# Delta stage: order of the Q, K and V projections and convolutions within a pair of heads

**Profile.** How to read it: one execution, slowest core, us unless ns; L and a number is a source line. 1 busy time by engine, 2 the same in 40 slices (tenths; PEclk the granted TensorE clock), 3 DMA queues, 4 the chain that set the end, 5 groups by cost and what they waited for, 6 DMA issues and landing times. The chain is left out here.

```text
span 1063.1 us, 16414 instructions; the slowest of 8 cores (1056.6 to 1063.1 us)
## 1 busy us (share of the span) xinstructions
PE 897.5 (84%) x4919; PEld 709.5 (67%) x4919; DVE 578.8 (54%) x1302; ACT 568.6 (53%) x1262; POOL 527.5 (50%) x765
## 2 busy tenths in 40 slices
PE   4865999999869999856887988979889798889768
PEld 2324777777546777524776877868778688779646
DVE  3343455455425444565677675767757677555211
ACT  2834444444335555356484765747667485654332
POOL 0101444444204666414777675876757677677100
PEclk8967999999959999986899999989999899899758
DMA  6002246111011000043100101001010101000000
GB/s 186 13 0 75 88 159 193 40 40 41 1 32 40 1 1 1 0 113 100 45 4 19 47 20 57 21 7 50 21 56 21 53 4 31 1 11 2 1 0 11
DMA packets 16746, 42.70 MB, mean 40 GB/s; under 512 B 4066, under 2 KB 7266, under 8 KB 15730
## 3 DMA queue, kind: packets, MB, share of 16 engines
q1 hardware_dynamic: 16660, 41.65, 12.6%
HBM read 41.35 MB, written 0.29 MB: 39 GB/s over the span
## 5 line engine op out<-in xcount | busy, mean ns | idle before, releaser
L1973 POOL TENSOR_TENSOR dl_kq<-dl_kq,dl_dec 128x256 f32<-128x256 f32 x112 | 79.9, 713 | 113.8 <-PE dl_k L1445 113.8
L1445 PE MATMUL dl_k<-dl_kq,dl_ks 128*128 128x128 f32 (+1 forms) x896 | 111.7, 278 | 2.6 <-POOL dl_ks L1976 1.6
L1445 PEld LDWEIGHTS dl_k<-dl_kq,dl_ks 128*128 128x128 f32 x896 | 107.2, 194 | 3.9 <-issue 2.2
L1410 PE MATMUL dl_a<-XN_part,dl_w_part 128*128 128x512 f32 (+2 forms) x384 | 85.6, 362 | 19.5 <-DVE XN L1782 13.8
L756 POOL TENSOR_TENSOR att_prob<-att_prob,att_inv 128x128 f32<-128x128 f32 (+1 forms) x64 | 46.0, 719 | 80.6 <-DVE att_inv L780 79.0
L1976 POOL TENSOR_TENSOR dl_ks<-dl_ks,dl_dec 128x256 f32<-128x256 f32 x112 | 85.6, 764 | 0.0
L1859 DVE TENSOR_TENSOR dl_tm<-dl_tm,dl_t 128x256 f32<-128x256 f32 x112 | 46.5, 416 | 69.2 <-PE dl_t L1480 68.6
L1410 PEld LDWEIGHTS dl_a<-XN_part,dl_w_part 128*128 128x128 f32 x384 | 60.7, 197 | 31.7 <-DVE XN L1782 17.4
L568 PE MATMUL att_lin<-XN_part,att_qk_part 128*128 128x512 f32 x192 | 61.0, 456 | 10.1 <-ACT att_qk_part L661 10.1
L1045 POOL TENSOR_TENSOR moe_up_part<-moe_up,moe_up_part 128x512 fp32r<-128x512 f32 x25 | 31.9, 1278 | 68.5 <-ACT moe_up_part L993 68.5
L1480 PE MATMUL dl_t<-dl_z,dl_ts 128*128 128x128 f32 x384 | 61.6, 304 | 1.8 <-ACT dl_z L1687 1.8
(11 more groups left out here) (275 smaller groups left out, 2347.9 us busy)
## 6 DMA issues: line engine op xcount, KB each, us to landing
dw_proj<-in_delta_w SPq DMA_DIRECT2D x8, 1152.0 KB, 5.8
att_w<-in_attn_w SPq DMA_DIRECT2D x16, 512.0 KB, 4.0
moe_up<-in_ff_up SPq DMA_DIRECT2D x5, 1024.0 KB, 6.8
dl_beta<-beta_rows SPq DMA_DIRECT2D x16, 256.0 KB, 3.5
moe_down<-in_ff_down SPq DMA_DIRECT2D x5, 512.0 KB, 8.5
dw_out<-in_delta_w SPq DMA_DIRECT2D x8, 256.0 KB, 5.4
moe_up<-in_ff_up SPq DMA_DIRECT2D x1, 1280.0 KB, 8.2
memory_w<-in_l0w SPq DMA_DIRECT2D x1, 1024.0 KB, 9.9
```

Of the source, the lines that this page charges most:

```text
L1410: mm = nc.tensor.matmul(out[:, 0:width], w_parts[w][:, b, (KC * m + c) * P:(KC * m + c + 1) * P], rhs(x, c), start=n == 0, stop=n == len(p ...
L1445: mm = nc.tensor.matmul(bank_k[b][:, c * CH:c * CH + reads * HALF], ks[p][:, at], second, start=True, stop=True)
L1973: nc.gpsimd.tensor_tensor(halves_of(keys, 1), halves_of(keys, 1), bcast(d[:, :, 0], 2, half), ALU.mult).then_inc(b_kd.sem, 1)
```

**Starting point.**

| what | value |
|---|---|
| median of 3 runs | 1065.53 us (1063.8 to 1065.56) |
| the profiled execution's own time | 1065.04 us |
| its span, slowest core | 1063.1 us (cores: 1056.6 to 1063.1) |
| TensorE matmul busy | 897.5 us, 84% |
| VectorE / ScalarE / GpSimd busy | 578.8 / 568.6 / 527.5 us |
| granted TensorE clock by core, mean | 0.917 to 0.926 of full speed |
| TensorE busy, 780 to 820 us (in the delta stage) | 38.60 of 40 us |
| from the first gate projection of one pair to the next's | 618.97 to 683.28 us, so 64.3 us |

**Reference program.**

```python
q = _short_conv(x @ Wq, conv_q)      # causal, 4 taps, then silu
k = _short_conv(x @ Wk, conv_k)
v = _short_conv(x @ Wv, conv_v)
q, k = _l2norm(q), _l2norm(k)
beta = jax.nn.sigmoid(x @ Wb)
g = -jnp.exp(A_log) * jax.nn.softplus(x @ Wf1 @ Wf2 + dt_bias)
def step(S, inp):
    q_t, k_t, v_t, ge_t, b_t = inp   # ge = exp(g)
    S = S * ge_t[..., None]
    upd = (v_t - einsum(k_t, S)) * b_t[..., None]
    S = S + einsum(k_t, upd)
    return S, einsum(q_t, S) * scale
gate_o = x @ Wg + bg
out = (rmsnorm(o) * silu(gate_o)) @ Wo
```

**Modification.** Before, a pair projected Q, K and V in this order, each followed by its convolution, then the decay (G), the norms of Q and K, V's transposes, and the gate. Now it is K, Q, decay, norm of K, norm of Q, V, gate. V's convolution lies in step 6; its silu and transposes are done by new functions `late`, called with the pair before, in steps 1 to 3 of the next pair's time. The places of nearly all pieces of A are new, and so is the order of A, B and C within a step on each engine. V's weights are split a pair later.

```diff
-EARLY = (D_Q, D_K, D_V, D_F2)
+EARLY = (D_Q, D_K, D_F2)
...
-    (Q0, K0, V0, G0, QS0, KS0, VT0, GT0) = range(0, 16, 2)
-    LIN = ((0, 0), (0, 1), (0, 2), (1, 0), (1, 1), (2, 0), (2, 1), (3, 0), (4, 0), (4, 1), (5, 0), (6, 0), (7, 0), (7, 1), (8, 0), (8, 1))
-    TAKE = ((0, 0), (0, 1), (0, 2), (1, 0), (1, 1), (2, 0), (2, 2), (3, 0), (4, 1), (4, 2), (5, 1), (6, 1), (7, 0), (7, 1), (8, 0), (8, 1))
-    SILU = ((1, 0), (1, 1), (1, 2), (2, 1), (2, 2), (3, 1))
-    SOFT = ((4, 0), (5, 2))
-    DECAY = ((7, 0), (7, 1))
-    LOGS_NEXT = (3, 2)
-    CONV = ((0, 1), (0, 2), (1, 0), (1, 2), (2, 1), (3, 0))
-    SUM = ((4, 2), (6, 0))
-    NORM_Q, NORM_K = ((6, 0), (6, 1)), ((6, 2), (7, 2))
-    SQUARE = ((2, 0), (2, 1), (3, 0), (3, 1))
-    TIMES_BETA = ((7, 2), (8, 1))
-    SPLIT_HIGH = {(1, 2): D_G, (6, 0): D_Q, (6, 2): D_K, (7, 2): D_V, (8, 0): D_F2}
-    SPLIT_LOW_POOL = {(3, 2): D_G, (8, 0): D_Q, (8, 2): D_F2}
-    SPLIT_LOW_DVE = {(8, 0): D_K, (8, 2): D_V}
+    (K0, Q0, G0, KS0, QS0, V0, GT0) = range(0, 14, 2)
+    LIN = ((0, 0), (0, 1), (1, 0), (1, 2), (3, 1), (3, 2), (4, 0), (4, 1), (4, 2), (5, 0), (5, 1), (6, 0), (8, 0), (8, 2))
+    TURN = ((2, 2), (3, 0))
+    SILU = ((0, 1), (1, 2), (2, 0), (2, 2))
+    SILU_V = ((1, 0), (1, 1))
+    SOFT = ((3, 1), (4, 1))
+    DECAY = ((6, 0), (8, 2))
+    LOGS_NEXT = (2, 2)
+    CONV = ((0, 1), (0, 2), (1, 1), (2, 0), (6, 1), (6, 2))
+    SUM = ((4, 1), (5, 0))
+    NORM_K, NORM_Q = ((4, 1), (8, 0)), ((7, 2), (8, 0))
+    SQUARE = ((1, 0), (3, 1), (3, 2), (4, 2))
+    TIMES_BETA = ((6, 1), (7, 0))
+    SPLIT_HIGH = {(2, 0): D_V, (2, 2): D_G, (6, 1): D_K, (7, 0): D_Q, (7, 2): D_F2}
+    SPLIT_LOW_POOL = {(3, 1): D_G, (7, 1): D_Q, (8, 0): D_F2}
+    SPLIT_LOW_DVE = {(3, 1): D_V, (8, 0): D_K}
...
+                        if part[0] == "A" and late is not None and 1 <= i <= PAIRS:
+                            late(i - 1, s, k)
...
@@ PE
-                if e >= G0 + PB:
-                    pe.wait_ge(*a_took.at(i, e - 1))
-                elif e >= PB:
-                    pe.wait_ge(*a_conv.at(i, TAPS * (e - 1)))
-                else:
-                    pe.wait_ge(*a_took.at(i - 1, 15 + e))
+                if e0 == K0:
+                    pe.wait_ge(*a_took.at(i - 1, GT0 + b + 1))
+                elif e0 == Q0:
+                    pe.wait_ge(*a_conv.at(i, TAPS * (K0 + b + 1)))
+                elif e0 == G0:
+                    pe.wait_ge(*a_conv.at(i, TAPS * (Q0 + b + 1)))
+                    pe.wait_ge(*a_vtook.at(i - 1, b + 1))
+                elif e0 == GT0:
+                    pe.wait_ge(*a_conv.at(i, TAPS * (2 * PB + b + 1)))
+                else:
+                    pe.wait_ge(*a_took.at(i, e - PB + 1))
...
+            def late(i, s, k):
+                if (s, k) in TURN:
+                    b = TURN.index((s, k))
+                    if i + 1 < PAIRS:
+                        pe.wait_ge(*a_conv.at(i + 1, TAPS * (Q0 + b + 1)))
+                    pe.wait_ge(*a_took.at(i))
+                    pe.wait_ge(*a_silu_v.at(i, b + 1))
+                    for c in range(NC_):
+                        mm = nc.tensor.transpose(bank_a[b][:, c * P:(c + 1) * P], vc[:, b, c * P:(c + 1) * P], eye)
+                    mm.then_inc(a_turned.sem, 1)
...
@@ PE, ACT, DVE, POOL
-            turns("B0 C0 A0 B1 C1 A1 B2 C2 A2", A, Bp, Cp)
+            turns("A0 B0 C0 A1 B1 C1 A2 B2 C2", A, Bp, Cp, late=late)
...
-            turns("B0 C0 A0 B1 C1 A1 B2 C2 A2", A, Bp, Cp, close=logs_next)
+            turns("B0 C0 A0 B1 C1 A1 C2 A2 B2", A, Bp, Cp, late=late, close=logs_next)
...
-            turns("C0 B0 A0 B1 C1 A1 B2 C2 A2", A, Bp, Cp)
+            turns("B0 C0 A0 C1 A1 B1 B2 A2 C2", A, Bp, Cp)
...
-            turns("B0 C0 A0 B1 C1 A1 B2 C2 A2", A, Bp, Cp)
+            turns("B0 A0 C0 A1 C1 B1 C2 A2 B2", A, Bp, Cp)
```

More of the change, by code:

```diff
@@ L1206, in delta_stage @@
     QT0 = HALF_T - QPAD
-    (Q0, K0, V0, G0, QS0, KS0, VT0, GT0) = range(0, 16, 2)
-    LIN = ((0, 0), (0, 1), (0, 2), (1, 0), (1, 1), (2, 0), (2, 1), (3, 0), (4, 0), (4, 1), (5, 0), (6, 0), (7, 0), (7, 1), (8, 0), (8, 1))
-    TAKE = ((0, 0), (0, 1), (0, 2), (1, 0), (1, 1), (2, 0), (2, 2), (3, 0), (4, 1), (4, 2), (5, 1), (6, 1), (7, 0), (7, 1), (8, 0), (8, 1))
-    SILU = ((1, 0), (1, 1), (1, 2), (2, 1), (2, 2), (3, 1))
-    SOFT = ((4, 0), (5, 2))
-    DECAY = ((7, 0), (7, 1))
-    LOGS_NEXT = (3, 2)
-    CONV = ((0, 1), (0, 2), (1, 0), (1, 2), (2, 1), (3, 0))
-    SUM = ((4, 2), (6, 0))
-    NORM_Q, NORM_K = ((6, 0), (6, 1)), ((6, 2), (7, 2))
-    SQUARE = ((2, 0), (2, 1), (3, 0), (3, 1))
-    TIMES_BETA = ((7, 2), (8, 1))
-    SPLIT_HIGH = {(1, 2): D_G, (6, 0): D_Q, (6, 2): D_K, (7, 2): D_V, (8, 0): D_F2}
-    SPLIT_LOW_POOL = {(3, 2): D_G, (8, 0): D_Q, (8, 2): D_F2}
-    SPLIT_LOW_DVE = {(8, 0): D_K, (8, 2): D_V}
-    FREE_AFTER = {D_Q: K0, D_K: V0, D_V: G0, D_F2: QS0, D_G: GT0 + PB}
+    (K0, Q0, G0, KS0, QS0, V0, GT0) = range(0, 14, 2)
+    ITEMS = GT0 + PB
+    LIN = ((0, 0), (0, 1), (1, 0), (1, 2), (3, 1), (3, 2), (4, 0), (4, 1), (4, 2), (5, 0), (5, 1), (6, 0), (8, 0), (8, 2))
[13 more added lines that the diff above has]
+    SPLIT_LOW_DVE = {(3, 1): D_V, (8, 0): D_K}
+    FREE_AFTER = {D_K: K0 + PB, D_Q: Q0 + PB, D_F2: G0 + PB, D_V: V0 + PB, D_G: GT0 + PB}
     with ExitStack() as ctx:
@@ L1275, in delta_stage @@
         bank_a, bank_k, bank_t, bank_c = ([pb(f"{n}{i}") for i in range(2)] for n in "aktc")
-        a_lin, b_kk, b_turned, b_zl, b_tl, c_turned, c_kt, c_rl, c_ul, c_ol, c_sl, c_nl, c_wl = tallies(
-            "pe", a_lin=16, b_kk=2 * (LEVELS + 1), b_turned=2 * (LEVELS - 1), b_zl=2 * LEVELS, b_tl=2 * (LEVELS - 1), c_turned=PB, c_kt=PB, c_rl=NC_ - 1, c_ul=NC_, c_ol=OC,
+        a_lin, a_turned, b_kk, b_turned, b_zl, b_tl, c_turned, c_kt, c_rl, c_ul, c_ol, c_sl, c_nl, c_wl = tallies(
+            "pe", a_lin=ITEMS, a_turned=PB, b_kk=2 * (LEVELS + 1), b_turned=2 * (LEVELS - 1), b_zl=2 * LEVELS, b_tl=2 * (LEVELS - 1), c_turned=PB, c_kt=PB, c_rl=NC_ - 1, c_ul=NC_, c_ol=OC,
             c_sl=NC_ - 1, c_nl=PB, c_wl=KC)
-        (a_took, a_silu, a_rs, a_abs, a_soft, a_ln, a_nega, a_dec, b_ts, b_zed, c_tt, c_kst, c_gs, c_u, c_o, c_sq, c_log, c_rs) = tallies(
-            "act", a_took=16, a_silu=6, a_rs=4, a_abs=PB, a_soft=PB, a_ln=PB, a_nega=2, a_dec=PB, b_ts=2 * (LEVELS - 1), b_zed=4 * (LEVELS - 1), c_tt=PB,
+        (a_took, a_vtook, a_silu, a_silu_v, a_rs, a_abs, a_soft, a_ln, a_nega, a_dec, b_ts, b_zed, c_tt, c_kst, c_gs, c_u, c_o, c_sq, c_log, c_rs) = tallies(
+            "act", a_took=ITEMS, a_vtook=PB, a_silu=4, a_silu_v=PB, a_rs=4, a_abs=PB, a_soft=PB, a_ln=PB, a_nega=2, a_dec=PB, b_ts=2 * (LEVELS - 1), b_zed=4 * (LEVELS - 1), c_tt=PB,
             c_kst=PB, c_gs=PB, c_u=NC_, c_o=OC, c_sq=PB, c_log=PB, c_rs=PB)
@@ L1320, in split_of, with turns @@
         def split_of(i, m):
-            return i if m == D_G else i + 1
-        def turns(order, A, Bp, Cp, close=None):
+            return i if m in (D_G, D_V) else i + 1
+        def turns(order, A, Bp, Cp, late=None, close=None):
             for i in range(PAIRS + 2):
@@ L1410, in A @@
                         mm = nc.tensor.matmul(out[:, 0:width], w_parts[w][:, b, (KC * m + c) * P:(KC * m + c + 1) * P], rhs(x, c), start=n == 0, stop=n == len(passes) - 1)
-                elif e0 in (QS0, KS0):
-                    n = e - QS0
+                else:
+                    n = e - KS0
                     width = HALF_T if e0 == QS0 else T
@@ L1415, in A @@
                     mm = nc.tensor.matmul(out[:, 0:width], ones, norm[:, n, 0:width], start=True, stop=True)
-                else:
-                    pe.wait_ge(*a_silu.at(i, 5 + b))
+                mm.then_inc(a_lin.sem, 1)
+            def late(i, s, k):
[5 more added lines that the diff above has]
+                    pe.wait_ge(*a_silu_v.at(i, b + 1))
                     for c in range(NC_):
-                        mm = nc.tensor.transpose(out[:, c * P:(c + 1) * P], vc[:, b, c * P:(c + 1) * P], eye)
-                mm.then_inc(a_lin.sem, 1)
+                        mm = nc.tensor.transpose(bank_a[b][:, c * P:(c + 1) * P], vc[:, b, c * P:(c + 1) * P], eye)
+                    mm.then_inc(a_turned.sem, 1)
             def Bp(i, s, k):
@@ L1507, in Cp @@
                         pe.wait_ge(*c_tt.at(i))
-                        pe.wait_ge(*a_took.at(i))
+                        pe.wait_ge(*a_vtook.at(i))
                     if k == 0 and ci > 0:
@@ L1582, in take @@
                 act.wait_ge(*a_lin.at(i, e + 1))
-                if e < G0:
-                    m = e // PB
-                    if m == 0:
-                        act.wait_ge(*a_nrm.at(i - 1, b + 1))
[L1588 to L1594, removed]
+                e0 = e - b
+                if e0 in (K0, Q0, V0):
+                    if e0 == K0:
+                        act.wait_ge(*a_nrm_k.at(i - 1, b + 1))
+                    elif e0 == Q0:
+                        act.wait_ge(*a_nrm.at(i - 1, b + 1))
+                    else:
```

(55 more changed lines are left out.)

**Predicted.** It took TensorE, idling at projection banks still being convolved, as the engine others wait for. Net 6 - 3 = 3 us in seven pairs, 21 us: 1065.5 - 21 = 1044.5, rounded to 1045 us, range 1029 to 1064.

**After the run.** The kernel now needs 3.4% less time.

The changed kernel is faster: its ratio to the kernel before is 0.966, with a 95% interval of 0.964 to 0.969. With the median of four runs of the kernel before, 1064.66 us, and the unrounded ratio, that is 1064.66 x 0.9662 = 1028.7 us; its undisturbed runs took 1027.5, 1028.1 and 1029.6 us.

The account below looks back on a forecast made before the run.

Parts of the forecast that it names:

- idle time of TensorE that goes: Delta stage: TensorE's waits to overwrite projection banks still being convolved, about 6 us a pair, most of which should go.
- idle time that comes back: Steps 6 and 4: a new wait of 1.5 us in each ahead of the inverse's update, 3 us a pair.
- net: 6 - 3 = 3 us saved in each of seven overlapped pairs, 21 us in all.
- TensorE is what the others keep waiting for, and it idles for convolutions: Delta stage, some 5.5 pairs: TensorE waited 22.6 us for V's convolution and 10.0 us for K's.
- About 6 us a pair: TensorE's idle time at projection banks, about 6 us in a pair of 64.3 us; most should go.
- V's late convolution and the softplus sum bring back 3 us a pair: On VectorE ahead of the inverse's update, steps 6 and 4: estimated new wait 1.5 us each, partly hidden by products.
- VectorE's free time (1.16 us): Before the inverse's update at 661.04 us, VectorE had only 1.16 us free to take V's convolution and the softplus sum.
- Each convolution gets a step of other work before its bank is needed: Head of a pair: two convolutions remain, each with a step of other work before its bank is needed.
- The first pair stays about equal: The first pair, which runs alone, was to keep about its time; only seven overlapped pairs gain.

**Why the prediction was right in direction and too small in size.**

The main cause of the gain is one wait. In the kernel before, TensorE's queue held the decay projection of a pair's second head at a place where its bank was still being read by V's convolution, so TensorE stood still for 3.80 us in each pair, with the products of the pair before queued behind it. With only that projection (and ScalarE's read of it) put two places later in the kernel before, the kernel took 1030.25 us, a ratio of 0.969 (0.967 to 0.971); the whole change has 0.966 (0.964 to 0.969).

What the forecast had against what core 4 shows over five pairs, in us a pair:

| term | forecast | measured |
|---|---|---|
| idle time of TensorE that goes | 6 | 6.9 (22.6 for V's convolution, 7.0 for copies of the inverse, 3.5 of K's 8.4, 1.6 for Q's, in five pairs) |
| less busy time in the same matmuls | not in the sum | 2.3 |
| idle time that comes back | 3 | 2.7 |
| net | 3 | 6.6 |

- **"TensorE is what the others keep waiting for, and it idles for convolutions": right.** Over five pairs TensorE was idle for 39.6 of 324.0 us before and for 18.4 of 291.1 us after, and the wait for V's convolution is gone.
- **"About 6 us a pair" saved, counted from idle time alone: the step that failed for the size.** It put the slower matmuls behind the gap at nothing. In the kernel before, the clock granted to TensorE averaged 0.77 in the 12 us around the 3.80 us gap, and a group of eight matmuls took 1.91 us behind it against 1.07 us in the changed kernel. TensorE's busy time over five pairs fell by 11.7 us, 2.3 us a pair, which is most of the 3.6 us a pair that the forecast was short. The projection moved alone brought 7.0 of these 11.7 us, with the stretch's clock going from 0.96 to 1.00. The other 4.7 us came at a clock of 1.00 in both kernels; their cause stays open.
- **"V's late convolution and the softplus sum bring back 3 us a pair": the step that failed in its mechanism.** With V's convolution nearly left out of the changed kernel the ratio was 0.967, the same as with it, so its price was 0 and not 1.5 us. The softplus sum was not tested by itself; TensorE had no wait for the update of the inverse behind either of them, where it had waited 7.0 us in five pairs before. The forecast read VectorE's free time (1.16 us) at the place of the kernel before. At the new place V's first convolution ran from 664.34 to 666.65 us, while TensorE was still making what the update needs, and the update and its copies were done 0.8 us before TensorE came to use them.
- **What did come back stands elsewhere, and that its sum is near 3 is luck.** TensorE now waits 9.4 us in five pairs for GpSimd's product on the keys, 1.9 us a pair, and 2.5 us for ScalarE. The forecast named neither.
- **"Each convolution gets a step of other work before its bank is needed": right for V and Q, in part for K, and with the orders needed as well.** TensorE still waits 1.0 us a pair for K's convolution. The forecast gave the new order of the three streams (A, B and C) within a step no weight. With the four old orders the changed kernel had a ratio of 0.982, with TensorE's old order alone 0.977, so the new places without the new orders bring half of the gain.
- **"The first pair stays about equal": wrong on some cores.** Between the first and second pair the time grew from 58.2 to 62.8 us on core 4, where one copy on VectorE took 7.93 instead of about 1.2 us and TensorE waited 6.36 us for what stood behind it.

For the whole span of core 4, six pairs take 32.9 + 7.4 = 40.3 us less, and 8.4 us are given back at the beginning and the end. The forecast had 21 us for seven pairs: 3 us a pair in place of 6.7.

That V's convolution was long is only part of the wait. With it cut from 2.31 to 0.74 us in the kernel before, TensorE still waited 2.23 us at the same place, because VectorE had to wait for a product of TensorE and do five other operations first; the ratio was 0.981. Moving the waiting piece gave 0.969. What stood at the head of TensorE's queue mattered more than the length of the operation that it waited for.

The difference of 0.003 between the one moved projection and the whole change is inside the intervals, though per pair the changed kernel is 1.4 us faster on core 4 (58.2 against 59.7 us, unrounded 58.21 and 59.66). It is given back at the beginning and the end; how much of it by the copy and how much by the rest was not taken apart. The new orders at the old places were not tried.

**What to carry to other kernels.**

Look for the longest single wait of the busiest engine and ask first what stands behind it in that queue: putting the waiting piece behind ready work of the other streams can be worth as much as moving the whole producer. Price such a gap with the matmuls behind it, read at both clock levels, and not by its length alone. Before a delay on another engine is given a price, read what that engine and the busiest one do at the new place, since the free time at the old place need not be the same there; and when the places change, the order within a step has to be tried with them.

**What the hardware showed that was not expected.**

The clock falls within a pair. On core 4, before, it was granted 1.00 of full speed up to the 3.80 us gap (643.39 to 647.19 us), 0.50 behind it, where the group of eight matmuls took 1.91 us, and 1.00 again some 6 us behind the gap. These are the lower (1.2 GHz) and the upper (2.4 GHz) of its two levels; at the upper the same group took 1.07 to 1.14 us. The rows have the columns of the five pairs; the last two are the 12 us around the gap and the 12 us behind:

```profile
639.00:643.00 4.00, 3.70 (x29) 3.56 (x30) 2.09 (x7) 2.54 (x5) 1.65 (x4) 1.00 0.01 4
643.00:647.00 4.00, 0.39 (x4) 0.20 (x2) 3.50 (x8) 0.42 (x2) 4.00 (x8) 0.81 0.00 0
648.70:650.50 1.80, 1.80 (x10) 1.80 (x9) 0.00 (x0) 1.60 (x4) 0.04 (x1) 0.50 0.00 0
652.80:656.00 3.20, 3.20 (x31) 3.20 (x31) 1.47 (x5) 1.67 (x2) 0.89 (x2) 1.00 0.81 280
```

```profile
639.00:651.00 12.00, 7.91 (x46) 7.28 (x47) 5.73 (x15) 5.01 (x12) 7.39 (x12) 0.77 0.02 3
651.00:663.00 12.00, 12.00 (x99) 11.90 (x99) 6.80 (x18) 8.97 (x22) 4.80 (x10) 0.94 0.36 122
```

The Trainium skill, page "TensorE: Matmul & The Clock Gate", section "What's actually happening", says that the throttled state is the default and that activity releases it; this trace agrees, as the fall comes with the idle time, the rise follows matmuls without a gap, and the five pairs without that idle time have 1.00.

A VectorE instruction was held up until GpSimd's unbroken row of work had ended: in the changed kernel a copy took 7.9 us on three of the eight cores against 1.2 us, and in its place a product took 8.47 us on two cores against 1.3 to 1.8 us, and not on the others at the same place of the program. The Trainium skill, page "SBUF — State Buffer", section "SBUF: two separate sides", says that VectorE's two-port copies and its instructions with two SBUF inputs share a port pair with GpSimd, which one of them holds for a whole instruction while the other blocks. The traces fit that for both forms; the hold spanned some dozen GpSimd instructions here, which is more than one. Why it came on some cores only stays open.
